# A graph layer and a mixture of experts on one core: the wide-score programs moved to the front of the edge block, and the output weights' parts made in attention's last slot

## The chip, the cores and the metric

The kernel runs on one core of one Trainium2 chip. The metric is the device time in microseconds, the median of several executions; lower is better. TensorE (PE in the profile) multiplies matrices and loads its weights beside that (PEld), VectorE is DVE, ScalarE is ACT, GpSimd is POOL, SyncE is SP. SP, ACT and POOL issue transfers.

## What is computed

The reference, cut to what matters (x is 1250 x 512, there are 20000 edges sorted by target, 8 heads of 64, 8 experts of width 256; everything is float32):

```
def gnn(x, src, dst):                     # 8 heads
    Wx = x @ Ws[h] + Wb[h]
    s = leaky_relu(Wx[dst] @ a_w[h,:64] + Wx[src] @ a_w[h,64:] + a_b[h], 0.2)
    alpha = segment_softmax(s, dst)
    return segment_sum(alpha * Wx[src], dst)
x = x + gnn(layernorm(x))
h = layernorm(layernorm(x)) * ln_g + ln_b
q, k, v = heads(h @ Wq), heads(h @ Wk), heads(h @ Wv)
q, k = l2norm(q) * 8 * qn_g, l2norm(k) * 8 * kn_g
o = softmax(causal(q @ k.T / 8)) @ v
y = o @ Wo
gate = softmax(y @ gate_W + gate_b)
x = x + sum_e gate[e] * (gelu(y @ W1[e] + b1[e]) @ W2[e] + b2[e])
```

## The kernel before

The program is a row of blocks. In a block each engine has its own program, and semaphores join them; at a block's end every engine drains and all five meet at a barrier (`barrier_Pool_Activation_PE_DVE_SP_release` in the lists of instructions) before the next block starts.

- `project_nodes`: layer norm, the products with Ws, the tables of rows and scores in DRAM. Its last work is on POOL: eight indirect gathers (L154) of rows for the first edges.
- `find_maxima`: exact maxima per target, needed only where the scores span more than 50. SP, POOL, DVE and PE load `wide_range` (L571) and branch over the whole body where it is 0 (L572), as it is with these inputs. ACT has no program here. The block's end is L582.
- `sum_edges`: 13 units, 12 of 13 tiles of 128 edges and a tail unit of one tile, which comes second. SP loads the targets and the window of scores (L783, L784), POOL gathers a row per edge (L154, one instruction per tile), DVE makes transposed one-hot rows (L845), PE multiplies them with the scores (L956), DVE makes logits (L861 to L864), ACT the exponentials (L913), DVE weighs the rows (L871), and PE sums them with one-hot matrices that ACT makes (L923, L927) in L969. Before its first one-hot matrix, ACT issues six small column loads (L903, L907). Each engine first loads `passes` (L765). The gathers of a unit wait until the sums of the unit three before are done (`summed`); the tail's and the next unit's wait for nothing.
- `project_heads`: second layer norm, Wq, Wk, Wv, as three products of high and low fp32r parts.
- `attend`: 24 slots, 8 heads by 3 chunks of 512, 512 and 256 queries. For each slot PE makes scores twice, once for the maxima and once transposed (L1602, L1603) in steps `kt` over key tiles; ACT writes exp of each step (L1467), and PE multiplies the last slot's weights with the values (L1618). ACT copies results to `OT` (`results`) for heads 0 to 6. Their sums make a round trip through DRAM (SP's `sums_row`, `weight_sums`, `inverse_row`), and DVE multiplies by the inverses (`divide`, L1522). The last head's three chunks are divided by DVE straight from PSUM (`last_results`, L1531 and L1533).
- `combine_heads`: Wo is split into `Wo_hi` (ACT, L1713) and `Wo_lo` (DVE, L1758). Then come five steps of 256 columns, the middle three as a hardware loop: `part(n)` splits OT (ACT L1716, DVE L1743), `product(n)` makes y in four banks of PSUM (48 matmuls of L1781, read by ACT L1721 and DVE L1750), `gate(n)` is 12 matmuls of L1791 for the gate's logits. Between product(0) and the loop (`between`) ACT splits the gate's weights (L1731) and expert 0's (L1734), DVE makes `gate_lo` (L1755), and PE waits for it.
- `run_experts`: for each expert the hidden layer (L1986), gelu on ACT, the result (L1999), which DVE adds to X times the gate (L1967).

The tile called `rows_then_sums_then_results` in the code is `s_then_sums_then_results` in the profile's names.

## Time and profile before

| what | time |
|---|---|
| median of 3 runs | 897.32 us (897.18 to 900.44) |
| profiled execution | 897.97 us, its span 896.2 us |
| PE busy | 774.5 us, 86% of the span |
| DVE, POOL, ACT busy | 491.6, 361.2, 331.2 us |
| mean granted TensorE clock | 0.938 of full speed |

The span runs from the first to the last instruction of the one core; 1.8 us of the profiled execution lie around it. "Idle before" with an arrow in a row names what released the engine. Instructions that only the engine's sequencer handles (branches, register loads, DRAIN, semaphores) have the engine's name with a q.

### The profile page before, as it was taken

The numbers are of one execution on the slowest core, as the hardware profiler recorded it, in microseconds if no ns is written. First come the engines' busy times: TensorE is split into PE (matmuls) and PEld (weight loads), VectorE is DVE, ScalarE is ACT, GpSimd is POOL, SyncE is SP. The second block draws the span as 40 slices with busy tenths as digits, with TensorE's granted clock in tenths as the row PEclk, the third lists the DMA queues.
The fourth block names the chain that finished last, engine by engine and source line by source line (L and its number), as shares of the span: only waits on it lengthen the run. The fifth ranks groups of instructions, "written<-read, shape, count | busy, mean of one in ns | idle before, by whom it ended". The sixth has DMA issues, their size and how long they took to land. (4 is left out here: it accounts for less than half of the span.)

```text
span 896.2 us, 12251 instructions
## 1 busy us (share of the span) xinstructions
PE 774.5 (86%) x4089; PEld 620.1 (69%) x4089; DVE 491.6 (55%) x890; ACT 331.2 (37%) x706; POOL 361.2 (40%) x363
## 2 busy tenths in 40 slices
PE   4950898878786699986999999996999999999998
PEld 3630676766675478864677767775876888888886
DVE  5880677666575877748456666665335233322233
ACT  3421543333331444434454455552441312333221
POOL 1015677777772122006454555520221233443231
PEclk9985799899899799995999999998998999999999
DMA  8526798988984200001000000003030011100003
GB/s 192 193 69 176 233 325 274 302 276 279 309 248 152 96 0 1 0 0 48 1 2 15 16 17 16 16 16 110 1 86 13 1 48 47 47 14 32 0 1 115
DMA packets 53058, 84.84 MB, mean 95 GB/s; under 512 B 22875, under 2 KB 26971, under 8 KB 53008
## 3 DMA queue, kind: packets, MB, share of 16 engines
q0 software_dynamic: 12512, 41.61, 15.0%
q1 hardware_dynamic: 35102, 38.56, 13.7%
q10 hardware_dynamic: 5394, 4.03, 1.5%
q8 instruction: 27, 0.44, 0.2%
q14 instruction: 23, 0.19, 0.1%
HBM read 72.32 MB, written 11.87 MB: 94 GB/s over the span
## 5 line engine op out<-in xcount | busy, mean ns | idle before, releaser
L1967 DVE SCALAR_TENSOR_TENSOR X<-psum,gates,X 128x512 f32<-128x512 f32 x80 | 60.1, 751 | 146.8 <-PE psum L1999 146.8
L969 PE MATMUL psum<-G,onehot 128*128 128x260 f32 x468 | 117.6, 415 | 11.0 <-DVE G L871 11.0
L154 POOL DMA_INDIRECT G<-source_table,sources x109 | 106.0, 973 | 43.5 <-issue 39.5
L969 PEld LDWEIGHTS psum<-G,onehot 128*128 128x128 f32 x468 | 96.3, 208 | 29.4 <-DVE G L871 13.1
L1886 POOL TENSOR_TENSOR hid_lo<-hid,hid_hi 128x1024 fp32r<-128x1024 f32 (+1 forms) x24 | 48.3, 2029 | 136.5 <-ACT hid_hi L1919 136.5
L1916 ACT ACTIVATE hid<-psum,b_col 128x512 f32<-128x512 f32 (+1 forms) x48 | 29.5, 615 | 149.5 <-PE psum L1986 136.2
L1500 DVE TENSOR_REDUCE part_max<-psum 128x1 f32<-128x512 f32 (+1 forms) x112 | 61.5, 581 | 35.5 <-PE psum L1583 25.0
L1602 PE MATMUL psum<-Qs,K_hi 128*128 128x256 f32 (+3 forms) x176 | 75.6, 433 | 3.0 <-ACT PT L1467 2.7
L1583 PE MATMUL psum<-K_hi,Qs 128*128 128x512 f32 (+2 forms) x144 | 66.0, 517 | 8.5 <-DVE part_max L1500 4.7
L1618 PE MATMUL psum<-w_stage,Vs 128*128 128x512 f32 (+1 forms) x192 | 72.4, 473 | 0.1
L871 DVE TENSOR_TENSOR G<-G 128x512 f32<-128x512 f32 x109 | 68.6, 696 | 0.9 <-ACT G L913 0.9
L1467 ACT ACTIVATE w_stage<-psum 128x512 f32<-128x512 f32 (+1 forms) x96 | 43.8, 471 | 57.1 <-PE psum L1603 56.7
L1603 PE MATMUL psum<-queries_maxima,K_lo 128*128 128x256 f32 (+3 forms) x176 | 55.7, 322 | 0.0
L1407 POOL TENSOR_SCALAR_AFFINE_SELECT PT<-PT 128x128 f32<-128x128 f32 x48 | 18.4, 398 | 87.0 <-ACT PT L1467 86.4
L956 PE MATMUL psum<-window_rows,onehot_T 128*128 128x16 bf16 (+1 forms) x471 | 14.0, 170 | 45.0 <-DVE onehot_T L845 45.0
L923 ACT ACTIVATE onehot<-iota_row,relative_targets 128x128 f32<-128x128 f32 x157 | 48.2, 386 | 0.0
L1467 ACT ACTIVATE PT<-psum 128x256 f32<-128x256 f32 (+1 forms) x80 | 30.7, 394 | 47.2 <-PE psum L1603 47.2
L956 PEld LDWEIGHTS psum<-window_rows,onehot_T 128*128 128x128 bf16 (+1 forms) x471 | 13.0, 97 | 49.1 <-issue 31.6
L1602 PEld LDWEIGHTS psum<-Qs,K_hi 128*128 128x128 f32 x176 | 34.9, 198 | 17.1 <-issue 5.2
L1583 PEld LDWEIGHTS psum<-K_hi,Qs 128*128 128x128 f32 x144 | 29.7, 207 | 23.6 <-DVE part_max L1500 11.2
L1618 PE MATMUL psum<-PT,Vs 128*128 128x256 f32 (+3 forms) x160 | 44.8, 395 | 0.0
L154 POOL DMA_INDIRECT s_then_sums_then_results<-source_table,sources x40 | 38.8, 969 | 12.2 <-issue 12.2
(267 smaller groups left out, 1711.3 us busy)
## 6 DMA issues: line engine op xcount, KB each, us to landing
w_stage<-in_L_ffn_W_dram SPq DMA_DIRECT2D x16, 512.0 KB, 4.6
targets_row<-target_table SPq DMA_DIRECT2D x12, 416.0 KB, 11.5
held<-sums SPq DMA_DIRECT2D x13, 260.0 KB
sums<-flush SPq DMA_DIRECT2D x13, 260.0 KB, 3.8
source_table<-row SPq DMA_DIRECT2D x10, 260.0 KB, 2.1
sums<-zeros ACTq DMA_DIRECT2D x1, 2600.0 KB, 9.5
QT<-inverse_row SPq DMA_DIRECT2D x7, 320.0 KB, 3.7
out_dram<-X SPq DMA_DIRECT2D x4, 512.0 KB
```

What stands on the lines that cost most here:

```text
L154: nc.gpsimd.indirect_dma_start(G[0:ne, t, :], None, source_table, bass.IndirectOffsetOnAxis(ap=sources[0:ne, n:n + 1], axis=0)).then_inc(g ...
L871: nc.vector.tensor_tensor(by_head(G[u % SETS]), by_head(rows_of(u, k)), G[u % SETS][0:ne, t, D:ROW].rearrange("p (h o) -> p h o", o=1).bro ...
L923: last = nc.scalar.activation(onehot[o][0:ne, t, :], iota_row[0:ne, :], ACT.Abs, bias=relative[0:ne, g * TG + t:g * TG + t + 1], scale=-1.0)
L969: last = nc.tensor.matmul(psN[b][i], onehot[o][0:ne, t, :], G[b][0:ne, t, i * HALF:(i + 1) * HALF], start=(t == 0), stop=(t == nt - 1))
L1467: nc.scalar.activation(PT[s % 2][kt][:, lo:hi], psK[n % 2][:, lo:hi], ACT.Exp).then_inc(weighed, 1)
L1500: nc.vector.tensor_reduce(to, region[s % REGIONS][:, 0:k1 - k0], X_AXIS, ALU.max, negate=True).then_inc(maxed, 1)
L1583: last = nc.tensor.matmul(region[s % REGIONS][:, a - k0:e - k0], Q[b][:, i * P:(i + 1) * P], K_hi[b][:, a:e], start=True, stop=not diagonal)
L1602: nc.tensor.matmul(out[:, lo:hi], K_hi[b][:, kt * P:(kt + 1) * P], Q[b][:, columns], start=True, stop=False)
L1603: nc.tensor.matmul(out[:, lo:hi], K_lo[b][:, kt * P:(kt + 1) * P], QM[b][:, columns], start=False, stop=True).then_inc(keyed, 1)
L1618: last = nc.tensor.matmul(psO[s % 2][:, lo:hi], Vs[h % 2][:, kt, :], PT[s % 2][kt][:, lo:hi], start=(kt == 0), stop=(kt == KEYS[c] - 1))
L1886: nc.gpsimd.tensor_tensor(hid_lo[:, :, n0:n1], hid[s][:, :, 0:n1 - n0], hid_hi[:, :, n0:n1].bitcast(F32), ALU.subtract).then_inc(hid_lo_re ...
L1967: nc.vector.scalar_tensor_tensor(X[:, t, :], psE[t % NO][:, :], gates[:, t, bass.ds(e, 1)], X[:, t, :], ALU.mult, ALU.add).then_inc(mixed, 1)
```

## The change

1. `find_maxima` becomes `maxima_of_wide_scores`. It opens no block and returns four programs, which stand at the front of SP's, POOL's, DVE's and PE's programs in the block of `sum_edges`. Its tiles are places in two of the gather buffers. Its body, still branched over with these inputs, gains closing waits.
2. Two tiles `parts_shared` of 128 x 2560 take the place of W_hi's first two tiles, HT_hi[0] and HT_lo[0], the first set of Q, K_hi, QM and K_lo, Wo_hi and Wo_lo, and the second set of expert parts, one after the other.
3. ACT makes `Wo_hi` in four pieces of 128 x 512 in attention's last slot, after its exponentials 1, 3, 5 and 7. DVE makes `Wo_lo` in four pieces after `last_results` of chunk 0 and before `divide(H-2)`.
4. The last head's chunks 1 and 2 are no longer divided in `attend`. They stay in PSUM and are divided in `combine_heads`, 256 columns at a time, in each iteration of the loop before its `part`. ACT waits for `left_divided` there. y moves to banks 0 to 3, the logits to bank 4.
5. PE waits for `gate_lo` in each `gate(n)` and no longer ahead of the loop.

The diff's core:

```diff
-            find_maxima(nc, sem, carrier, psum, ident, wide_range, ...)
-            sum_edges(nc, sem, bank, bases, passes, ...)
+            wide = maxima_of_wide_scores(nc, sem, carrier, psum, ident, wide_range, ...)
+            sum_edges(nc, sem, bank, wide, bases, passes, ...)
...
             @block.sync
             def _(sp):
+                wide_sync(sp)
                 sp.sem_inc(qkv_loaded, 1)
...
+        Q = [first_set[0], sb("Qs1", [P, NP], F32R)]
+        K_hi = [first_set[1], sb("K_hi1", [P, NP], F32R)]
+        QM = [first_set[2], sb("queries_maxima1", [P, NP], F32R)]
+        K_lo = [first_set[3], sb("K_lo1", [P, NP], F32R)]
...
+        WO_STEPS = [1, 3, 5, 7]
...
+                def high_weights(i):
+                    if i == 0:
+                        act.wait_ge(wo_loaded, 16)
+                        act.wait_ge(keyed, NK * (H - 1))
+                    nc.scalar.activation(Wo_hi[:, i, :], Wo_raw[:, i, :], ACT.Copy).then_inc(wo_hi_ready, 1)
...
+                        if s == len(SLOTS) - 1 and kt in WO_STEPS:
+                            high_weights(WO_STEPS.index(kt))
...
+                def low_weights(i):
+                    dve.wait_ge(wo_hi_ready, i + 1)
+                    nc.vector.tensor_tensor(Wo_lo[:, i, :], Wo_raw[:, i, :], Wo_hi[:, i, :].bitcast(F32), ALU.subtract)
...
                 divide(H - 3)
-                last_results(0)
+                last_results()
                 invert_sums(H - 2)
+                for i in range(KC):
+                    low_weights(i)
                 divide(H - 2)
-                last_results(1)
-                last_results(2)
...
+        FIRST_LEFT = 4 * P // STEP
+        results_left = psum[:, 5 * 512:5 * 512 + NP - 4 * P]
...
-        psY, psL = bank[2:6], bank[6]
+        psY, psL = bank[0:4], bank[4]
...
-                act.wait_ge(wo_loaded, 16)
-                nc.scalar.activation(Wo_hi[:, :, :], Wo_raw[:, :, :], ACT.Copy).then_inc(wo_hi_ready, 1)
                 def part(n):
                     cols = bass.ds(n * STEP, STEP)
+                    if not isinstance(n, int):
+                        act.wait_ge(left_divided, n - (FIRST_LEFT - 1))
                     nc.scalar.activation(OT_hi[:, :, cols], OT[:, :, cols], ACT.Copy).then_inc(ot_hi_ready, 1)
...
+                def divide(n):
+                    left = bass.ds((n - FIRST_LEFT) * STEP, STEP)
+                    nc.vector.reciprocal(inverse[LAST, :], results_left[SUMS, left]).then_inc(left_inverted, 1)
+                    dve.wait_ge(left_inverted, n - (FIRST_LEFT - 1))
+                    nc.vector.tensor_tensor(OT[LAST, KC - 1, bass.ds(n * STEP, STEP)], results_left[LAST, left], inverse[LAST, :],
+                                            ALU.mult).then_inc(left_divided, 1)
...
-                dve.wait_ge(wo_hi_ready, 1)
-                nc.vector.tensor_tensor(Wo_lo[:, :, :], Wo_raw[:, :, :], Wo_hi[:, :, :].bitcast(F32),
-                                        ALU.subtract).then_inc(wo_lo_ready, 1)
...
                 def gate(n):
+                    pe.wait_ge(gate_lo_ready, 1)
...
-                in_steps(pe, lambda n: None, product, gate, lambda: pe.wait_ge(gate_lo_ready, 1))
+                in_steps(pe, lambda n: None, product, gate)
```

How the instructions stand. **SP, from the end of the branched-over body to the first load of a base** (L593 and L594 are the body's last transfer), before:

```order
L593 DMA window_table<-window 128x11x52 [waits shifts_ready]
L572 UNCONDITIONAL_BRANCH [waits shifts_stored]
L774 UNCONDITIONAL_BRANCH [waits barrier_Pool_Activation_PE_DVE_SP_release]
L765 TENSOR_LOAD passes
L765 ISA x2
L766 UNCONDITIONAL_BRANCH
L766 ISA
L771 TENSOR_LOAD bases
```

and with the change:

```order
L594 DMA window_table<-window 128x11x52 [waits shifts_ready]
L575 UNCONDITIONAL_BRANCH [waits shifts_stored]
L769 TENSOR_LOAD passes
L769 ISA x2
L770 UNCONDITIONAL_BRANCH
L770 ISA
L775 TENSOR_LOAD bases
```

The barrier between the body's end and the load of `passes` is gone. POOL, DVE and PE stand the same way. ACT loses a barrier too, and has no branch.

**ACT, attention's last slot and what follows it** (`w_stage2` and `PT1_4` to `PT1_9` take the exponentials of key tiles 0 to 9), before:

```order
L1467 ACTIVATE w_stage2<-psum 128x256 [waits keyed] x4
L1467 ACTIVATE PT1_4<-psum 128x256 [waits keyed]
L1467 ACTIVATE PT1_5<-psum 128x256 [waits keyed]
L1467 ACTIVATE PT1_6<-psum 128x256 [waits keyed]
L1467 ACTIVATE PT1_7<-psum 128x256 [waits keyed]
L1467 ACTIVATE PT1_8<-psum 128x256 [waits keyed]
L1467 ACTIVATE PT1_9<-psum 128x128 [waits keyed]
L1359 UNCONDITIONAL_BRANCH
L1710 UNCONDITIONAL_BRANCH [waits barrier_Pool_Activation_PE_DVE_SP_release]
L1713 ACTIVATE Wo_hi<-weights_ahead 128x2048 [waits wo_loaded]
L1716 ACTIVATE OT_hi<-rows_then_sums_then_results 128x4x256 x2
```

and with the change, up to the last exponential, which is followed by the barrier and at once by the OT_hi copies:

```order
L1486 ACTIVATE w_stage2<-psum 128x256 [waits keyed] x2
L1472 ACTIVATE parts_shared0<-weights_ahead 128x512 [waits keyed,wo_loaded]
L1486 ACTIVATE w_stage2<-psum 128x256 [waits keyed] x2
L1472 ACTIVATE parts_shared0<-weights_ahead 128x512
L1486 ACTIVATE PT1_4<-psum 128x256 [waits keyed]
L1486 ACTIVATE PT1_5<-psum 128x256 [waits keyed]
L1472 ACTIVATE parts_shared0<-weights_ahead 128x512
L1486 ACTIVATE PT1_6<-psum 128x256 [waits keyed]
L1486 ACTIVATE PT1_7<-psum 128x256 [waits keyed]
L1472 ACTIVATE parts_shared0<-weights_ahead 128x512
L1486 ACTIVATE PT1_8<-psum 128x256 [waits keyed]
L1486 ACTIVATE PT1_9<-psum 128x128 [waits keyed]
```

Four copies into `parts_shared0`, which is Wo_hi now, stand between exponentials.

**DVE, from the sums of head 6 to the first subtractions of the next block** (QT holds inverses here), before:

```order
L1517 RECIPROCAL weight_sums<-weight_sums 128x10 [waits sums_compact]
L1522 TENSOR_TENSOR rows_then_sums_then_results<-rows_then_sums_then_results,QT 64x1280 [waits inverse_spread]
L1531 RECIPROCAL QT<-psum 64x512 [waits o_read,attended]
L1533 TENSOR_TENSOR rows_then_sums_then_results<-psum,QT 64x512 [waits last_inverted]
L1531 RECIPROCAL QT<-psum 64x256 [waits o_read,attended]
L1533 TENSOR_TENSOR rows_then_sums_then_results<-psum,QT 64x256 [waits last_inverted]
L1359 UNCONDITIONAL_BRANCH
L1738 UNCONDITIONAL_BRANCH [waits barrier_Pool_Activation_PE_DVE_SP_release]
L1758 TENSOR_TENSOR Wo_lo<-weights_ahead,Wo_hi 128x2048 [waits wo_hi_ready]
L1743 TENSOR_TENSOR OT_lo<-rows_then_sums_then_results,OT_hi 128x4x256 [waits ot_hi_ready] x2
```

and with the change:

```order
L1538 RECIPROCAL weight_sums<-weight_sums 128x10 [waits sums_compact]
L1556 TENSOR_TENSOR parts_shared1<-weights_ahead,parts_shared0 128x512 [waits wo_hi_ready] x4
L1543 TENSOR_TENSOR rows_then_sums_then_results<-rows_then_sums_then_results,QT 64x1280 [waits inverse_spread]
L1372 UNCONDITIONAL_BRANCH
L1765 UNCONDITIONAL_BRANCH [waits barrier_Pool_Activation_PE_DVE_SP_release]
L1779 TENSOR_TENSOR OT_lo<-rows_then_sums_then_results,OT_hi 128x4x256 [waits ot_hi_ready] x2
L1786 TENSOR_TENSOR yT_lo<-psum,yT_hi 128x256 [waits y_hi_ready] x4
L1791 TENSOR_TENSOR gate_lo<-gate_weights,gate_hi 128x32 [waits gate_hi_ready]
```

The two divisions of the last head have left, and Wo_lo (`parts_shared1`) has moved ahead of the wait for `inverse_spread`. The divisions come back inside the loop of `combine_heads` on DVE, 256 columns in each iteration, ahead of its OT_lo:

```order
L1713 UNCONDITIONAL_BRANCH
L1713 ISA
L1769 RECIPROCAL last_inverse<-psum 64x256
L1771 ISA [waits left_inverted]
L1771 ISA
L1771 TENSOR_TENSOR rows_then_sums_then_results<-psum,last_inverse 64x256
L1778 REGISTER_ALU
L1779 ISA [waits ot_hi_ready]
L1779 TENSOR_TENSOR OT_lo<-rows_then_sums_then_results,OT_hi 128x4x256
```

## Rows read from the trace of the kernel before

**Rows 1.** Page, part 1: busy time, share of the span, instructions.
```profile
PE 774.5 (86%) x4089; PEld 620.1 (69%) x4089; DVE 491.6 (55%) x890; ACT 331.2 (37%) x706; POOL 361.2 (40%) x363
```

**Rows 2.** L275, first block's end: engine, op, ns min/median/max, start.
```profile
L275 POOLq DRAIN  x1: 10267/10267/10267, 67.2 to 67.2; - x1
L275 ACTq EVENT_SEMAPHORE  x1: 17/17/17, 77.6 to 77.6; - x1
```

**Rows 3.** L572 and L765: the branch over the maxima, the load of passes.
```profile
L572 POOLq COMPARE_BRANCH  x1: 53/53/53, 78.4 to 78.4; - x1
L572 PEldq COMPARE_BRANCH  x1: 370/370/370, 78.6 to 78.6; - x1
...
L765 POOLq TENSOR_LOAD <-passes x1: 307/307/307, 79.3 to 79.3; - x1
```

**Rows 4.** Timeline 60 to 112: start, us, engine, line, op, [idle before].
```profile
79.35 0.40 ACTq L903 DMA_DIRECT2D ln_g_col<-in_L_ffn_ln_g_dram  x1
...
81.21 0.94 POOL L154 DMA_INDIRECT G<-source_table,sources  x1 [6.94 <-issue]
...
90.32 0.20 DVE L864 TENSOR_SCALAR shifted<-logit 128x64 f32<-128x64 f32 x1
...
92.18 0.24 ACT L913 ACTIVATE G<-shifted 128x64 f32<-128x64 f32 x1
...
93.20 14.60 PE L969 MATMUL psum<-G,onehot 128*128 128x260 f32 x52 [2.03 <-DVE G L871]
...
108.61 0.94 POOL L154 DMA_INDIRECT G<-source_table,sources  x1 [4.00 <-PE psum L969]
```

**Rows 5.** Timeline 600 to 665, attention's last slot into the output projection.
```profile
602.40 0.38 ACT L1467 ACTIVATE w_stage<-psum 128x256 f32<-128x256 f32 x1 [0.71 <-PE psum L1603]
...
609.41 1.48 DVE L1522 TENSOR_TENSOR s_then_sums_then_results<-s_then_sums_then_results,QT 64x1280 f32<-64x1280 f32 x1 [5.12 <-DMA QT<-inverse_row]
...
610.41 2.54 PE L1618 MATMUL psum<-PT,Vs 128*128 128x256 f32 x12
...
616.89 0.43 DVE L1533 TENSOR_TENSOR s_then_sums_then_results<-psum,QT 64x256 f32<-64x256 f32 x1
...
617.62 1.91 ACT L1713 ACTIVATE Wo_hi<-weights_ahead 128x2048 fp32r<-128x2048 f32 x1 [9.09 <-PEq L1359]
...
619.44 1.99 ACT L1716 ACTIVATE OT_hi<-s_then_sums_then_results 128x1024 fp32r<-128x1024 f32 x2
...
620.58 1.19 PE L1781 MATMUL psum<-OT_hi,Wo_hi 128*128 128x256 f32 x4 [7.62 <-ACT OT_hi L1716]
...
630.29 0.77 PE L1781 MATMUL psum<-OT_hi,Wo_hi 128*128 x4 [1.42 <-DVE gate_lo L1755]
```

**Rows 6.** L1359, end of the attention block, TensorE.
```profile
L1359 PEldq DRAIN  x1: 3865/3865/3865, 609.1 to 609.1; - x1
```

**Rows 7.** Windows: stretch, length, busy (x) by engine, granted clock, DMA.
```profile
617.00:620.00 3.00, 0.00 (x0) 0.00 (x0) 0.76 (x2) 2.38 (x2) 0.00 (x0) 0.67 0.14 12
...
620.50:628.90 8.40, 8.15 (x48) 7.48 (x48) 4.90 (x6) 2.08 (x4) 0.00 (x0) 0.74 0.67 239
628.90:630.20 1.30, 0.00 (x0) 0.00 (x0) 0.52 (x2) 1.29 (x3) 0.00 (x0) 1.00 0.00 0
...
637.40:644.50 7.10, 7.10 (x62) 6.77 (x61) 2.79 (x6) 2.89 (x6) 0.00 (x0) 1.00 0.00 0
```

**Rows 8.** Single lines; the last is L1701, the expert weights' loads.
```profile
L1073 ACT ACTIVATE qkv_HT_hi<-qkv_HT x10: 629/632/634, 297.5 to 382.3; 128x512 fp32r<-128x512 f32 x10
...
L1157 DVE TENSOR_TENSOR qkv_HT_lo<-qkv_HT,qkv_HT_hi x10: 691/693/695, 298.2 to 383.0; 128x512 fp32r<-128x512 f32 x10
...
L1531 DVE RECIPROCAL QT<-psum x3: 1750/3348/3351, 600.0 to 615.1; 64x512 f32<-64x512 f32 x2, 64x256 f32<-64x256 f32 x1
...
DMA to landing us min/median/max: 4.3/5.6/6.8
```

**Rows 9.** Chain that ended last, from 662.19 on: share by line.
```profile
by line: PE psum L1999 12.5%; PE psum L1986 12.3%; DVE X L1961 0.3%; PE psum L2015 0.2%; DVE gatesT L1958 0.2%; PE psum L2008 0.1%; DVE X L1967 0.1%; PE psum L1975 0.1%; issue 0.0%
```

276 lines of the change are left out of this document (139 added, 137 removed).

## The prediction

> **What bounds the kernel now.** I read the page's shares first, then the chain that ended last, then the timeline at the two places that the change touches, with the sequencers' own instructions (drains, branches, register loads) beside it, and last the windows for the clock. PE is busy 86% of the span and no other engine over 55% [rows 1]. The chain that ended last is nearly all PE in the experts, from 662 us to the end [rows 9]. The change leaves the order of that stage alone, so the stage keeps its length, and what is gained ahead of it should reach the end whole. Two places ahead of it are not PE at work. One is the entry into the edge sums, where POOL stands still for 6.94 us between two gathers [rows 4]. The other is the stretch from attention's last matmul to the steady loop of the output projection, where PE waits 7.62 us for ACT's OT_hi and 1.42 us for `gate_lo` [rows 5].
>
> **Part 1, the barrier at the edge sums.** The first block ends when POOL's drain ends, 67.2 + 10.27 = 77.5, and the barrier lets go at 77.6 [rows 2]. The change doesn't touch that. Then POOL's branch over the maxima ends at 78.45, PE's later (78.6 + 0.37 = 78.97), and only after the barrier that waits for all does POOL load `passes`, at 79.3 [rows 3]. Without it POOL goes on at 78.45: 0.8 us earlier. SP stands the same way, with the same 0.8. ACT has no branch. It would issue its first column load right behind the barrier at 77.6 where it now does so at 79.35 [rows 2, 4], so ACT moves by 1.7.
>
> Which of the two counts? The first unit's logits are ready at 90.32 + 0.20 = 90.52, but ACT reads them only at 92.18, with no idle time shown ahead of it: it was busy with its one-hot matrices, which follow its loads [rows 4]. So ACT is late by 1.66. Moved by 1.7 it is done at 90.5, and the logits, moved by 0.8, are ready at 89.7. ACT stays last, and the first weighed tile, PE's sums of unit 0 (93.20, 14.60 us long), and POOL's gather that waits for them (108.61, after 4.00 us idle) all move by ACT's 1.7. POOL reaches that wait at 104.6, 4 us early, so its own 0.8 doesn't matter. Behind it POOL's gathers follow each other without a wait and carry the stage, so the shift stays. The bounds: 0.8, if something that moves only with SP or POOL is last, and 1.7. I take **1.65**, nearest to the row at which ACT was seen to be late.
>
> The Trainium skill speaks against this part: "NRT & Kernel Launch", section "Instruction fetch mechanics", says that a taken branch whose target isn't in the fetched window stalls the engine for a fetch, and here the load of `passes` now comes right behind such a branch. The trace has the same jump with the same length: 53 ns on POOL and 370 ns on PE [rows 3], so a stall of 0.3 us at most shows, and ACT, which is last, has no jump. By the rule the sum would shrink only if SP or DVE stalled for more than the 0.8 us by which they are ahead.
>
> **Part 2, attention's end.** DVE has work until 616.89 + 0.43 = 617.32, and ACT starts the next block 0.30 later, at 617.62. PE's last matmuls end at 610.41 + 2.54 = 612.95 [rows 5], and its drain at 609.1 + 3.87 = 612.97 [rows 6]. What DVE does in the end is `divide(H-2)`, which waits for a transfer until 609.41 and takes 1.48, and then two divisions of the last head, from 610.9 to 617.32. These leave the block. What comes in must not be late itself:
> - DVE's four Wo_lo pieces are of the shape of L1157's 0.69 us each [rows 8], 2.8 in all. They fall into the 5.12 us in which DVE waits for the transfer before 609.41 [rows 5], and the last of them waits for ACT's last piece, made at about 607.8 (exponential 3 starts at 602.40 [rows 5], four more at 1.1 each, 0.38 and then 0.63), so it ends at 608.5. Nothing is late. If that cover were gone, DVE would end at 613.7 at worst instead of 610.9, and the barrier would be 0.7 later.
> - ACT's four Wo_hi pieces are like L1073's 0.63 us [rows 8]. They stand between exponentials of 0.38 us ahead of which ACT sits idle for 0.71, released by PE [rows 5], one every 1.1 us. A piece fits into that idle time, or at the chunk's start, where they come closer, delays the next one by up to 0.4. PE needs an exponential only two steps on (two banks take turns), so that is hidden. Bounds: nothing, and 4 x 0.4 = 1.6 if PE waited each time.
>
> So DVE is ready at 610.9 and PE ends last: the barrier follows 612.97, and ACT's OT_hi starts 0.26 after it (0.30 between DVE's end and ACT's start now, 0.26 of it behind the drain), at about 613.25.
>
> **Part 3, the start of the output projection.** Now Wo_hi takes 1.91 us, then OT_hi's first half is done and PE starts at 620.58, 1.14 after ACT began it at 619.44 [rows 5]. With the change OT_hi is first: 613.25 + 1.14 = 614.4. PE starts **6.2 us** earlier.
>
> Then the clock. PE was idle from 612.95 to 620.58, the granted clock fell to a mean of 0.67 between 617 and 620 (the lower of its levels, 1.2 GHz, for most of that), and product(0)'s 48 matmuls took 620.58 to 628.9 at a mean of 0.74 [rows 7]. With the change PE's gap is 1.4 us. A gap of the same length, 628.9 to 630.2, with PE idle all through, shows 1.00 [rows 7], so PE should stay at 2.4 GHz. An iteration of the loop at that clock is 48 + 12 = 60 matmuls; 62 in 7.10 us [rows 7] make 0.115 to 0.118 each, so 48 take 5.7. Added is a wait of about 0.3 for OT_lo: it can start when PE does, and takes about 1.2 (twice the 0.69 of half its size [rows 8] is a bound, 1.4), while PE has 8 matmuls or 0.95 us ahead of it. So 8.3 becomes 6.0: **2.3 us**. If the clock fell all the same, only the two old waits for Wo_lo and OT_lo would go, about 0.4.
>
> **Part 4, the wait for `gate_lo`.** PE idles from 628.9 to 630.29. Now it goes straight into the loop, and gate(0), 5.7 us later, finds `gate_lo` made. I take **1.2** of the 1.42 [rows 5], since entering the loop isn't free; bounds 0.9 and 1.42.
>
> **Part 5, what the loop gets.** In each of three iterations DVE makes a reciprocal of 64 x 256 (1.75, the least in L1531 [rows 8]) and a product (0.43 [rows 5]), and ACT's OT_hi waits for them. What is queued behind that wait on ACT are the four copies of y, and PE waits for y's banks. DVE's circle: 2.2, OT_hi 1.0 (half of 1.99 [rows 5]), OT_lo 1.2 and four low parts of y at some 0.43 (as the product of the same width), 6.1 to 6.4 us, against PE's 7.1. So PE stays the bound, by 0.7. The first iteration is the tight one: product(0) ends at 614.4 + 6.0 = 620.4, ACT copies the last y (0.4), then the gate's weights (0.2 at a guess) and expert 0's (two of OT_hi's size, 2.0), to 623.1; DVE's division ends at about 624.0; OT_hi 625.1; the first copy of y and its low part 626.9. PE wants that bank after product(1) and gate(0), at 620.4 + 7.1 = 627.5. 0.6 us are left. Expert 0's loads are issued from about 614.2 on, behind two small ones, and land 4.3 to 6.8 us after issue [rows 8], by 621; ACT wants them at 621.1. Taken at nothing, with a bound of 2.
>
> **The sum.** 1.65 + 6.2 + 2.3 + 1.2 = 11.35. Nothing is added on PE's path. The profiled execution, 897.97, becomes 886.6. It stands 0.65 over the median of the runs, 897.32, so the median becomes **886.0**.
>
> **Rivals.**
> - *The edge stage gives only 0.8.* SP's transfers for targets or POOL's gathers could be what is last, for they compete with ACT's column loads, which now come earlier. Against: ACT's 1.66 of lateness in the rows. Time 886.9. Chance 0.15.
> - *The loop's new chain binds.* The 0.6 us of part 5 is thin, and late expert weights or a slow division would use it up. Each of three iterations could lose up to 1, the first up to 2: 887.5 to 889. Chance 0.13.
> - *The clock falls in the short gap or shortly behind it.* Part 3's 2.3 becomes 0.4: 888. Against: the window of 1.3 us at 1.00. Chance 0.07.
> - *It doesn't do what it says.* A wait that the rows don't show (ACT's pieces in the last slot holding PE, or the barrier meeting something other than PE) takes back over half: 892.8 or more, near 894. Chance 0.03.
> - *Slower than before.* If PE were held at 1.2 GHz through the whole projection, its 35 us of matmuls at 2.4 GHz would take 70, and the time would be 886.0 + 2.3 + 35 = 923. From about 23 us at the lower level (half of each is lost, 11.4 in all) the gain is gone. Against: the mean of 0.74 over product(0) is about 4.4 us of the 8.4 at the lower level, and behind it the rows show 1.00 [rows 7]. Chance 0.02.
> - The forecast itself has the other 0.60, within 885 to 887.
>
> **How the numbers follow.** The range takes in the forecast, the edge rival, the loop rival and the clock rival: 884.8 to 889.0; its lower end stands 1.2 below the forecast for a `gate_lo` wait that goes whole (0.2), and for an OT_lo that costs no wait (0.3), with 0.7 left for the start of the other stages' clock changes. 0.5% is 4.5 us, about what a measurement of this kernel can tell from no change, so faster is below 892.8: 0.95. Within 0.5%: 0.03. Slower: 0.02.
>
> **What would show it.** The first gather behind the G_ahead gathers at 80.4 instead of 81.21, ACT's first column load at 77.7, and the gather after POOL's 4 us stop at 106.9 show part 1; 107.8 there would be the rival. The barrier at attention's end following PE's drain and not DVE's, with PE idle 1.4 us instead of 7.62, shows parts 2 and 3; the granted clock at 1.00 all through product(0), the 2.3. No idle time at the loop's first matmul shows part 4. Part 5 holds if PE has no wait for DVE's yT_lo or ACT's OT_hi in the loop. I would be wrong if PE's matmuls in attention's last slot had waits for the exponentials, or if the experts' stage had another length than before.

## The result, and the profile after

The changed kernel takes **890.36 us** (median of 6 runs, 887.58 to 891.18), the kernel before in the same comparison 897.25 (6 runs, 895.98 to 900.44): a ratio of 0.9912, 95% interval 0.9889 to 0.9935. The two medians lie 6.9 us apart. The ratio is that of the means and says 7.9 us, 5.8 to 10.0 by its interval. The prediction was 886.0 with a range of 884.8 to 889.0. The profiled execution took 891.06 (span 889.3), against 897.97 (span 896.2) before.

Page, part 1, of the kernel after (answers to [rows 1]): PE's share went from 86% to 87% because the span is shorter; its busy time is 1.4 us more.

```profile
PE 775.9 (87%) x4089; PEld 619.2 (70%) x4089; DVE 493.3 (55%) x895; ACT 331.8 (37%) x709; POOL 361.7 (41%) x363
```

To see where the gain went, read each stage from one barrier to the next. ACT's semaphore event at a block's end line tells when the barrier let go. The kernel before (its first block's is in [rows 2]; the first number after the durations is the start):

```profile
L773 ACTq EVENT_SEMAPHORE  x1: 17/17/17, 288.3 to 288.3; - x1
...
L1025 ACTq EVENT_SEMAPHORE  x1: 17/17/17, 402.6 to 402.6; - x1
...
L1694 ACTq EVENT_SEMAPHORE  x1: 17/17/17, 662.1 to 662.1; - x1
```

The kernel after, the same ends, with the drains that set attention's (answers to [rows 2] and [rows 6]):

```profile
L281 ACTq EVENT_SEMAPHORE  x1: 17/17/17, 78.8 to 78.8; - x1
...
L777 ACTq EVENT_SEMAPHORE  x1: 17/17/17, 288.8 to 288.8; - x1
...
L1034 ACTq EVENT_SEMAPHORE  x1: 17/17/17, 404.1 to 404.1; - x1
...
L1372 PEldq DRAIN  x1: 3865/3865/3865, 611.3 to 611.3; - x1
L1372 DVEq DRAIN  x1: 1517/1517/1517, 611.8 to 611.8; - x1
L1372 ACTq EVENT_SEMAPHORE  x1: 17/17/17, 615.3 to 615.3; - x1
...
L1721 ACTq EVENT_SEMAPHORE  x1: 17/17/17, 655.6 to 655.6; - x1
```

| stretch | before | after | gain |
|---|---|---|---|
| first block | 77.6 | 78.8 | -1.2 |
| edge sums, from the first barrier | 210.7 | 210.0 | 0.7 |
| heads' projection | 114.3 | 115.3 | -1.0 |
| attention, to the end of PE's drain | 210.4 | 211.1 | -0.7 |
| from there to the experts' barrier | 49.1 | 40.4 | 8.7 |
| experts, to the span's end | 234.1 | 233.7 | 0.4 |

PE's drain ends at 615.2, DVE's at 613.3: PE sets attention's barrier now, where DVE did (617.4 against 613.0). One profile of each kernel can't tell which of the small terms are chance; the experiments' profiles can.

Timeline of the kernel after, 78 to 112 us (answers to [rows 4]):

```profile
78.84 0.40 ACTq L911 DMA_DIRECT2D ln_g_col<-in_L_ffn_ln_g_dram  x1
...
81.70 0.95 POOL L160 DMA_INDIRECT G<-source_table,sources  x1 [6.20 <-issue]
...
83.10 0.42 SPq L789 DMA_DIRECT2D targets_row<-target_table  x1
...
89.43 0.65 DVE L853 TENSOR_SCALAR onehot_T<-targets_row,window_rows 128x1664 bf16<-128x1664 f16 x1 [21.38 <-DMA targets_row<-target_table]
...
90.24 0.84 ACT L935 ACTIVATE onehot<-onehot 128x768 f32<-128x768 f32 x1
...
92.76 0.26 ACT L921 ACTIVATE G<-shifted 128x64 f32<-128x64 f32 x1 [1.68 <-DVE shifted L872]
...
93.80 14.05 PE L978 MATMUL psum<-G,onehot 128*128 128x260 f32 x52 [0.51 <-DVE G L879]
...
108.65 0.95 POOL L160 DMA_INDIRECT G<-source_table,sources  x1 [3.41 <-PE psum L978]
```

ACT's loads start 0.04 behind the barrier, as predicted, and its one-hot matrices are done at 91.08. But now it waits 1.68 us for the logits. SP issued the first targets at 83.10, and DVE could use them at 89.43, 6.3 us later. Before it was 82.58 and 87.41, 4.8 us. (This is what "landed" means below: DVE's start on the targets, counted from their issue. DVE needs the window of scores too, which SP issues beside them.)

Timeline of the kernel after, 600 to 657 us (answers to [rows 5]):

```profile
603.16 0.62 ACT L1472 ACTIVATE parts_shared<-weights_ahead 128x512 fp32r<-128x512 f32 x1
...
606.75 0.38 ACT L1486 ACTIVATE PT<-psum 128x256 f32<-128x256 f32 x1 [0.71 <-PE psum L1626]
...
611.74 1.48 DVE L1543 TENSOR_TENSOR s_then_sums_then_results<-s_then_sums_then_results,QT 64x1280 f32<-64x1280 f32 x1 [1.18 <-DMA QT<-inverse_row]
...
612.58 2.54 PE L1641 MATMUL psum<-PT,Vs 128*128 128x256 f32 x12
...
615.42 2.01 ACT L1743 ACTIVATE OT_hi<-s_then_sums_then_results 128x1024 fp32r<-128x1024 f32 x2 [4.73 <-PEq L1372]
...
616.53 1.22 PE L1810 MATMUL psum<-OT_hi,parts_shared 128*128 128x256 f32 x8 [1.41 <-ACT OT_hi L1743]
...
624.41 4.76 POOL L1734 TENSOR_TENSOR expert_first_lo<-w_stage,expert_first_hi 128x1024 fp32r<-128x1024 f32 x2 [13.36 <-ACT expert_first_hi L1761]
...
627.68 2.58 DVE L1779 TENSOR_TENSOR OT_lo<-s_then_sums_then_results,OT_hi  x1 [1.37 <-ACT OT_hi L1743]
...
628.44 0.62 PE L1821 MATMUL psum<-yT_hi,gate_hi 128*8 x4
...
630.29 1.42 DVE L1786 TENSOR_TENSOR yT_lo<-psum,yT_hi 128x256 f32 x4
...
630.86 1.23 PE L1810 MATMUL psum<-OT_hi,parts_shared 128*128 x8 [0.87 <-DVE yT_lo L1786]
```

PE is idle 1.41 us at the barrier instead of 7.62. product(0) starts at 616.53 and product(1) at 622.68, 6.15 later, with no wait for `gate_lo`. Then, at product(2), comes a wait that was not there before: 0.87 us for `yT_lo`, behind an OT_lo that took 2.58.

Windows of the kernel after (columns as in [rows 7]); the granted clock is at its higher level throughout:

```profile
616.50:622.70 6.20, 6.12 (x49) 5.92 (x50) 3.63 (x5) 2.08 (x4) 0.00 (x0) 1.00 0.88 288
622.70:628.40 5.70, 5.70 (x50) 5.70 (x49) 3.42 (x5) 4.28 (x8) 3.98 (x2) 1.00 0.16 61
628.40:630.90 2.50, 1.63 (x15) 1.03 (x13) 2.47 (x3) 0.85 (x2) 0.78 (x1) 1.00 0.00 0
```

### The profile page after: what moved, and what is told of

Same layout as the page of the kernel before. It is cut to its first block and busy times, and to the rows that moved or that the text cites. A ratio compares the mean times of both kernels' runs of the same rounds, so it can differ in the third digit from the quotient of the medians.

```text
span 889.3 us, 12262 instructions
## 1 busy us (share of the span) xinstructions
PE 775.9 (87%) x4089; PEld 619.2 (70%) x4089; DVE 493.3 (55%) x895; ACT 331.8 (37%) x709; POOL 361.7 (41%) x363
## 3 DMA queue, kind: packets, MB, share of 16 engines
q0 software_dynamic: 12512, 41.61, 15.2%
## 5 line engine op out<-in xcount | busy, mean ns | idle before, releaser
L978 PE MATMUL psum<-G,onehot 128*128 128x260 f32 x468 | 115.8, 410 | 10.5 <-DVE G L879 10.5
L978 PEld LDWEIGHTS psum<-G,onehot 128*128 128x128 f32 x468 | 94.4, 204 | 28.9 <-DVE G L879 13.0
L965 PEld LDWEIGHTS psum<-window_rows,onehot_T 128*128 128x128 bf16 (+1 forms) x471 | 13.2, 97 | 47.6 <-issue 32.2
L978 PE MATMUL psum<-s_then_sums_then_results,onehot 128*128 128x260 f32 (+1 forms) x160 | 38.6, 399 | 5.7 <-DVE s_then_sums_then_results L879 5.7
L2029 PE MATMUL psum<-parts_shared,hid_hi 128*128 128x512 f32 x160 | 42.9, 390 | 0.0
L1606 PE MATMUL psum<-parts_shared 128*128 128x512 f32 (+2 forms) x72 | 34.0, 533 | 8.3 <-DVE part_max L1521 4.6
L2016 PE MATMUL psum<-yT_hi,parts_shared 128*128 128x512 f32 (+1 forms) x192 | 40.6, 354 | 0.0
L978 PEld LDWEIGHTS psum<-s_then_sums_then_results,onehot 128*128 128x128 f32 (+1 forms) x160 | 31.0, 197 | 11.8 <-DVE s_then_sums_then_results L879 7.0
```

What stands on the lines that cost most here:

```text
L978: last = nc.tensor.matmul(psN[b][i], onehot[o][0:ne, t, :], G[b][0:ne, t, i * HALF:(i + 1) * HALF], start=(t == 0), stop=(t == nt - 1))
L1606: last = nc.tensor.matmul(region[s % REGIONS][:, a - k0:e - k0], Q[b][:, i * P:(i + 1) * P], K_hi[b][:, a:e], start=True, stop=not diagonal)
L2016: last = nc.tensor.matmul(psH[(FC * s + f) % NB][:, 0:n1 - n0], w[:, c, f * P:(f + 1) * P], y[:, c, n0:n1], start=(i == 0 and c == 0), sto ...
L2029: last = nc.tensor.matmul(psE[t % NO][:, :], h[:, f, rows], w[:, f, :], start=(i == 0 and f == 0), stop=(i == 2 and f == FC - 1))
```

## The experiments

Ratios are to the kernel before on the same chip, with 95% intervals; they are good to 0.1 to 0.3%. Sizes of a microsecond are read from the traces, stage by stage. "First sums" is the time from the first barrier to PE's first sums of unit 0: 15.6 before, 15.0 after.

### Part 1 alone, and the rest alone

`front_only` is the kernel before with the new `maxima_of_wide_scores` and `sum_edges`; `rest_only` is the changed kernel with the old two:

```
-            wide = maxima_of_wide_scores(...)
-            sum_edges(nc, sem, bank, wide, ...)
+            find_maxima(...)
+            sum_edges(nc, sem, bank, ...)
```

> Part 1 alone: the kernel before, with the maxima's programs at the front of the block that sums edges and nothing else changed. Theory A (the logits became last, because the transfer of the first unit's targets landed 6.3 us after its issue instead of 4.8): the first unit's sums start 14.9 to 15.1 us behind the first block's barrier, not 15.6 as before and not 13.9 as my prediction says, and the gain is 0.7 to 1.2 us, 896.3. Rival B (my prediction; the late landing was chance): sums start at 13.9 to 14.0, ACT's exponential with no idle time ahead, gain 1.65, 895.6. Both: the projection of heads keeps its 114.3 us from barrier to barrier and four of its 512-column matmuls keep their pitch of 0.91 us (228 ns each), if the slower pitch after (0.93, 232 ns) comes from the shared tiles; a pitch of 232 ns here would say that it is chance.

> Parts 2 to 5 alone: the changed kernel with the maxima in a block of their own again. Theory A (the loss in the heads' projection and in attention comes from the new placement of tiles): projection of heads 115.2 to 115.5 us from barrier to barrier with a matmul pitch of 232 ns, attention from its barrier to TensorE's drain 211 or more; TensorE waits again 0.8 to 0.9 us for yT_lo at the second product of the loop; time 0.7 to 1.2 over the changed kernel, 891.3. Rival B (chance): 114.3 us with a pitch of 228 ns, attention's matmuls done 210.4 us behind its barrier, and the wait 0.87 us is there all the same.

`front_only`: 896.15, ratio 0.9980 (0.9967 to 0.9993), so 1.8 us, 0.6 to 3.0. First sums at 14.5, with 1.12 us idle ahead of ACT's exponential. Heads' projection 114.6, pitch 229 ns (the distance of two starts, mean over the matmuls that follow each other without a pause). The first sums lie 0.4 ahead of theory A's earliest and 0.5 behind rival B's latest, and the idle time speaks for A; the run's interval holds the gain of either.

`rest_only`: 889.85, ratio 0.990 (0.988 to 0.992). First sums at 15.8. Heads' projection 114.9, under theory A's 115.2 to 115.5, but the pitch is its 232. PE's drain to the experts' barrier 40.3, with the wait for yT_lo at 0.87.

So the entry of the output projection and its loss are fixed things, and so is the slower pitch: it goes with the tiles, as that stage's program is the same in both. Timelines of `front_only` and, behind it, of `rest_only`:

```profile
91.68 0.26 ACT L917 ACTIVATE G<-shifted 128x64 f32<-128x64 f32 x1 [1.12 <-DVE shifted L868]
...
92.77 13.85 PE L974 MATMUL psum<-G,onehot 128*128 128x260 f32 x52 [0.35 <-DVE G L875]
```

```profile
92.80 0.26 ACT L918 ACTIVATE G<-shifted 128x64 f32<-128x64 f32 x1 [0.32 <-DVE shifted L869]
...
93.83 13.14 PE L974 MATMUL psum<-G,onehot 128*128 128x260 f32 x52 [0.72 <-DVE G L876]
```

Their first barriers let go at 78.3 and 78.0. In `rest_only`, whose entry is that of before, ACT waits for the logits as well: the targets landed 6.5 us after issue. That ACT was last by 1.66 in the profile that I read hung on the 4.8 us of that one execution.

### The changed kernel once more

> The changed kernel once more, for its spread and a second profile. Theory A (my sum missed three fixed costs: about 0.7 in the edge sums, 1.0 in the loop behind GpSimd, 0.7 in the heads' projection): heads' projection 115.1 to 115.4 us from barrier to barrier with matmuls 232 ns apart, the wait of 0.87 us for yT_lo again, the first unit's sums 14.9 to 15.1 us behind the first barrier, time 8 to 9 us under the kernel before on the same chip. Rival B (the profile of the changed kernel was an unlucky one): some of these back at the values of before (114.3, 228 ns, no wait, 13.9), gain 11.

889.17, ratio 0.9911 (0.9885 to 0.9937): 8.8 us under the kernel before by the medians of this comparison, 8.0 by the ratio. All three fixed terms are there again: first sums 14.6 (0.3 under what was expected), heads 115.4 at 232 ns, the wait for yT_lo 0.89. Attention to PE's drain is 210.1, not 211.1: that 0.7 was chance. In 15 profiles with the new attention it lies between 209.7 and 211.3, mean 210.4, in the three with the old one between 210.1 and 210.4.

### GpSimd's low parts held back

```
             def _(pool):
+                pool.wait_ge(ot_lo_ready, NS)
                 for w in range(2):
                     pool.wait_ge(weights_hi, w + 1)
```

> The changed kernel, with GpSimd's low parts of expert 0's weights held back until VectorE has made the last OT_lo, so that the two engines don't work at once in the loop's first iteration. Theory A (OT_lo of the first iteration took 2.58 us instead of 1.23 since it met GpSimd's 4.76 us of work): it takes 1.2 to 1.3, TensorE has no wait ahead of product(2), the stage is 0.85 to 1.0 shorter (39.4 instead of 40.3 us from barrier to barrier), time 889.5. Rival B (VectorE's chain itself is too long, or OT_lo is slow for its own reasons): OT_lo stays at 2.5, the wait of 0.87 stays, time as the changed kernel, 890.4. If GpSimd's pieces became late for the experts, the experts' stage would start with a wait; they should end at about 648, 8 us ahead of their use.

889.25, ratio 0.9893 (0.9875 to 0.9910). The stretch from PE's drain to the experts' barrier is 39.2, not 40.4. Timeline of `pool_late`: OT_lo takes 1.22, and PE's next product follows without a wait.

```profile
625.68 1.22 DVE L1780 TENSOR_TENSOR OT_lo<-s_then_sums_then_results,OT_hi  x1 [1.37 <-ACT OT_hi L1744]
...
627.83 1.12 PE L1811 MATMUL psum<-OT_hi,parts_shared 128*128 x8
```

Theory A holds: the loss in the loop is VectorE standing still while GpSimd finishes an instruction. In the kernel after, GpSimd's two pieces run from 624.41 to 629.17. OT_lo starts at 627.68 and ends 1.09 behind 629.17. The trace of before had the same meeting with the other side waiting, and I had not read it. Timeline of the kernel before:

```profile
630.44 5.76 POOL L1707 TENSOR_TENSOR expert_first_lo<-w_stage,expert_first_hi 128x1024 fp32r<-128x1024 f32 x2 [21.55 <-ACT expert_first_hi L1734]
...
632.44 1.48 DVE L1743 TENSOR_TENSOR OT_lo<-s_then_sums_then_results,OT_hi  x1 [2.59 <-ACT OT_hi L1716]
...
639.51 1.23 DVE L1743 TENSOR_TENSOR OT_lo<-s_then_sums_then_results,OT_hi  x1 [2.10 <-ACT OT_hi L1716]
```

GpSimd paid 1.0 there (5.76 instead of 4.76), and VectorE 0.25. The Trainium skill, "SBUF — State Buffer", section "SBUF: two separate sides", describes it: a VectorE instruction with two inputs in SBUF and a GpSimd instruction that reads SBUF need one shared pair of ports, whichever starts first keeps it for its whole instruction, and the other blocks. The two traces agree: in the kernel after, OT_lo takes 1.49 us until GpSimd's instruction ends and then 1.09 of its own.

### ACT's columns in the first block

The six column loads leave `sum_edges` and stand behind `act.wait_ge(added, 32)` in `project_nodes`:

```
                 act.wait_ge(added, 32)
+                for col, vec in ((g_col, ln_g), (b_col, ln_b)):
+                    act.dma_start(col[:, :], vec.rearrange("(c p) -> p c", p=P), ...)
+                ...
```

> The changed kernel, with ACT's six loads of columns (1376 small packets) moved from the front of the edge sums to the end of ACT's program in the first block, where ACT waits from 61 us on. Theory A (these packets made the first unit's targets land late): targets land 4.8 us or less after issue, ACT's one-hot matrices are done 3 us or more before they are needed, the first unit's sums start 13.0 to 13.6 us behind the first barrier instead of 15.0, and the gain is 1.4 to 2.0 more, 888.7. Rival B (GpSimd's gathers, which start 1.4 us ahead of the transfer, make it late): landing stays at 6.0 to 6.5, sums start at 15.0, time as the changed kernel, 890.4.

891.11, ratio 0.9916 (0.9897 to 0.9935). The targets land 5.7 us after issue and first sums are at 14.05; in `best` below, with the same loads, 6.3 and 14.95. So ACT's packets are not what makes the targets late: theory A fell. Whether GpSimd's gathers are, as rival B says, no run tests. Nor did the stage gain, with 210.2: at its end PE waited 1.88 us for the last unit's rows, and its last sums ran partly at the lower clock level. Timeline and windows of `columns_early`:

```profile
278.94 5.46 PE L979 MATMUL psum<-G,onehot 128*128 128x260 f32 x16 [1.88 <-DVE G L889]
```

```profile
274.00:278.00 4.00, 3.07 (x15) 2.31 (x13) 1.27 (x5) 0.06 (x1) 0.00 (x0) 1.00 0.63 208
278.00:281.00 3.00, 2.06 (x8) 1.73 (x9) 2.50 (x4) 0.17 (x1) 0.00 (x0) 0.88 0.03 10
281.00:284.50 3.50, 3.41 (x10) 2.39 (x8) 0.00 (x0) 0.00 (x0) 0.00 (x0) 0.61 0.00 0
```

The same 16 matmuls took 5.46 again behind 2.34 us idle in `wo_in_combine` and 2.22 in `targets_first`, but 3.77, at a granted clock of 1.00, behind 2.22 in `best3` and 2.17 in `best2` and `shifted`. These 1.7 us are about half of the edge stage's spread (207.8 to 211.2 us over the profiles of kernels with part 1); the other half I have not explained.

### Half of the entry undone, either half

`wo_in_combine` makes the parts of Wo at the start of the projection again, in one piece each; `divisions_back` makes the last head's two divisions in attention again:

```
+                act.wait_ge(wo_loaded, 16)
+                nc.scalar.activation(Wo_hi[:, :, :], Wo_raw[:, :, :], ACT.Copy).then_inc(wo_made, 1)
                 in_steps(act, part, product, gate, first_weights)
```

```
                 divide(H - 2)
+                last_results(1)
+                last_results(2)
```

> The changed kernel with the parts of Wo made at the start of the output projection again (in one piece of 1.91 us on ACT, ahead of OT_hi, and one of 2.28 on VectorE), and the last head's divisions still in the loop: half of the entry's change undone. TensorE is idle for 1.41 + 1.91 = 3.3 us there. If the clock falls in a gap of that length as it did in 7.62 us, product(0) takes some 8 us instead of 6.15 and the time is the changed kernel's plus 1.9 + 0.5 (Wo_lo waited for) + 1.8, 4.2 in all; if it stays at 2.4 GHz, plus 2.4. The prediction's split of 6.2 (1.91 of it from Wo_hi) stands in either case if the gap is 3.3.

> The changed kernel with the last head's two remaining divisions at the end of attention on VectorE again (6.4 us), none in the loop; Wo's parts stay early: the other half of the entry's change undone. VectorE ends 6.4 us behind the 1.48 us of its last division but one, 4.3 us behind TensorE, so TensorE is idle for 5.9 to 6.1 us instead of 1.41 (4.6 more); the clock falls as in 7.62 us, and product(0) takes 7.9 to 8.4 instead of 6.15 (1.8 to 2.2 more). The wait of 0.87 us for yT_lo in the loop goes, as VectorE has less to do there (0.9 to 1.1 less). Time 5.3 to 5.9 over the changed kernel. If the wait stays, GpSimd alone makes it, without the divisions: 6.4 to 6.8 over.

`wo_in_combine`: 892.44, ratio 0.9936 (0.9919 to 0.9954); PE idle 3.21 us, product(0) 8.33 instead of 6.15 (0.64 of it waiting for Wo_lo), drain to barrier 44.3, 3.9 more. `divisions_back`: 894.27, ratio 0.9962 (0.9949 to 0.9975); PE idle 5.96, product(0) 7.30, drain to barrier 44.9, 4.5 more. Its wait for yT_lo is gone, which gives some 1.2 back: without the divisions in the loop, OT_lo and GpSimd meet as in the kernel before (1.49 and 5.75 us). The first came out near its falling-clock case (4.2), the second under its 5.3 to 5.9. There some 3.3 us of product(0) ran at the lower level (windows 620.4 to 622.4 at 0.50, 622.4 to 624.4 at 0.61), against about 4.4 before the change. Windows of `wo_in_combine`:

```profile
614.80:616.80 2.00, 0.01 (x1) 0.01 (x1) 0.97 (x1) 2.00 (x3) 0.00 (x0) 1.00 0.53 56
616.80:618.80 2.00, 1.36 (x7) 1.15 (x8) 2.00 (x2) 0.89 (x1) 0.00 (x0) 0.79 1.03 362
618.80:620.80 2.00, 2.00 (x10) 1.79 (x10) 1.59 (x2) 0.23 (x1) 0.00 (x0) 0.50 1.05 363
```

So undoing either half costs 3.9 or 4.5 us in the trace. Of that, 1.5 and 1.15 are what product(0) took longer apart from its wait for Wo_lo, an estimate of the clock's part, which is paid as long as either gap stays.

### The first unit's targets issued first

```
-                    base = fetch(p, 0)
-                    for u in range(SETS):
+                    load(p, 0)
+                    base = fetch(p, 0)
+                    for u in range(1, SETS):
                         load(p, u)
```

and in `load` the targets' transfer ahead of the window's.

> The changed kernel, with SyncE issuing the first unit's targets ahead of its window and of the fetch of held sums, so 1.2 us earlier. Theory A (since the change the transfer of the targets is what is last at the entry; it lands 5.9 to 6.3 us after its issue, whatever ACT does): the first unit's sums start 13.3 to 13.8 us behind the first barrier instead of 14.3 to 15.0, and 0.9 to 1.2 us is gained in the stage if its end isn't held up by the clock: 888 to 889 where the changed kernel stands at 889.5. Rival B (the landing is set by what else moves at that time, GpSimd's gathers above all, not by the issue): sums start where they did.

887.70, ratio 0.9895 (0.9878 to 0.9912). The targets are issued 2.55 us behind the first barrier instead of 4.3, and DVE can start 5.0 us later; the window of scores, issued behind them now, is what the profile puts that wait down to. First sums at 13.2, and no idle time ahead of ACT's exponential: ACT is last again. So it was SP's two loads, taken together, that were last in the changed kernel. Timeline of `targets_first`:

```profile
86.13 0.65 DVE L854 TENSOR_SCALAR onehot_T<-targets_row,window_rows 128x1664 bf16<-128x1664 f16 x1 [18.14 <-DMA window_rows<-window_table]
...
90.81 0.24 ACT L922 ACTIVATE G<-shifted 128x64 f32<-128x64 f32 x1
```

### Why the heads' matmuls got slower

`heads_order` moves two other tiles (`Hn`) ahead of the weights' parts, so these stand 4096 bytes further up. `rows_swapped` puts the parts of odd rows, not even ones, into the shared tiles:

```
-        HT_hi = [first_rows[0], sb("qkv_HT_hi1", [P, KC, P], F32R)]
+        HT_hi = [sb("qkv_HT_hi0", [P, KC, P], F32R), first_rows[0]]
```

> The changed kernel with the two tiles Hn of the heads' projection allocated ahead of the weights' parts, so that Wqkv_hi2 and the three Wqkv_lo stand 4096 bytes further up each partition, at addresses that they or their neighbours had before (178400, 186592, 194784, 202976). Theory A (the slower pitch comes from the weights' addresses, 4096 bytes off a step of 8192): the matmuls with these tiles go back from 232 to 228 or 229 ns, the stage from 115.2 to about 114.7. Rival B (it comes from something else in the sharing): 232 ns and 115.2 us stay.

> The changed kernel with the parts of the transposed rows exchanged in the heads' projection: those of odd rows stand in the shared tiles and those of even rows in tiles of their own. Theory A (matmuls are 5 ns slower where their stationary tile stands in the shared tiles): the pattern of pitches changes sides; for the second matrix now 233, 233, 233 ns (even rows) against 233, 229, 227 (odd rows), then the other way round. Rival B (it hangs on the weights' place, or on what VectorE and ACT do at that moment): the pattern stays as it is, and so do the mean of 232 ns and the 115.3 us of the stage.

`heads_order`: 889.56, ratio 0.9908 (0.9891 to 0.9926); 115.3 us and 232 ns stay, theory A fell. `rows_swapped`: 890.34, ratio 0.9928 (0.9910 to 0.9947); the second matrix now has 232, 230, 227 ns on even rows and 233, 233, 234 on odd ones, the sides exchanged. So the slowness goes with the tile that an operand stands in. The shared tiles begin at multiples of 64 bytes in each partition, all others of that stage 32 bytes off one, because seven small tiles stand ahead of them. That gave three more kernels: `aligned` and `before_aligned` put 32 unused bytes ahead of the weights' parts, `shifted` 32 ahead of the shared tiles and 32 behind them.

```
+        spacer = sb("spacer", [P, 8])
         W_hi = high_parts + [sb("Wqkv_hi2", [P, KC, D], F32R)]
```

> The changed kernel with 32 unused bytes in each partition ahead of the heads' weights, so that every tile of that stage begins at a multiple of 64 bytes, as the shared tiles do; nothing else moves. Theory A (a matmul of 512 columns is slower where its two operands' tiles are not both at the same place within 64 bytes, and tiles at 32 are a little slower than tiles at 0): the mean pitch goes from 231.9 to 227 or 228 ns, as in the experts' stage, where all tiles begin at multiples of 64 (226.8), and the stage from 115.3 to 113.8 or 114.2 us from barrier to barrier. Rival B (the shared tiles are slow for where they are, far from the others): 232 ns and 115.3 us stay.

> The changed kernel with 32 unused bytes ahead of the shared tiles and 32 behind them: now these begin 32 bytes off a multiple of 64, and so do the other tiles of the heads' projection, while in the experts' stage the shared tiles (those of odd experts) stand at 32 and all others at 0. Theory A (operands at different places within 64 bytes make it slow): heads back to about 229 ns and 114.4 us, as before the change; in the experts' stage the matmuls with shared tiles go from 226.7 to some 232 ns, 1056 / 2 of them, 2 to 3 us lost. Rival B: heads stay at 232 ns, experts at 226.7.

> The kernel before with the same 32 bytes ahead of the heads' weights, so that all tiles of the stage begin at multiples of 64 bytes instead of 32 off them. Theory A: mean pitch from 229.0 to 227 ns, stage from 114.3 to 113.6 or 114.0. Rival B (what was slow was the mixture alone): 229 ns stay.

| kernel | shared tiles, others of the heads (bytes mod 64) | pitch, heads | stage | experts, shared tiles' pitch | experts |
|---|---|---|---|---|---|
| before | none, 32 | 229.0 | 114.3 | none | 234.1 |
| after | 0, 32 | 231.9 | 115.3 | 226.9 | 233.7 |
| `aligned` | 0, 0 | 228.4 | 114.5 | 226.9 | 233.7 |
| `shifted` | 32, 32 | 228.6 | 114.6 | 233.4 | 235.9 |
| `before_aligned` | none, 0 | 228.4 | 114.6 | none | 233.9 |

Theory A holds for both stages: they are slower where operands' tiles begin at different places within 64 bytes. It is plain in the experts. Their tiles all begin at multiples of 64; with the shared ones shifted, their matmuls, and theirs alone, went from 227 to 233 ns, 6 ns more. In the heads' projection the places mix from one group of matmuls to the next, and the price does not fall on single matmuls so cleanly: in the kernel after, those with unlike places stand 232.4 to 233.0 ns apart, but those with like ones 230.8 to 231.4, where they take 228.4 to 229.0 when the whole stage is alike. Why they are slowed too is open. That both stand at 32 costs next to nothing (229.0 against 228.4), so in `before_aligned` its rival B stands, and `aligned` at 114.5 gained 0.3 less than expected. One line of `shifted` for each case, by source (ns min/median/max):

```profile
L2031 PE MATMUL psum<-parts_shared,hid_hi x160: 393/396/403, 703.6 to 883.2; 128*128 128x512 f32 x160
...
L2031 PE MATMUL psum<-expert_first_lo,hid_hi x80: 389/389/628, 674.9 to 855.2; 128*128 128x512 f32 x80
```

The three took 889.88, 890.55 and 898.92, ratios 0.9911 (0.9883 to 0.9939), 0.9921 (0.9896 to 0.9946) and 1.0003 (0.9989 to 1.0018): 0.7 us is too little for the time of a whole run to show.

### The versions that put the findings together

> The changed kernel with all three: GpSimd's low parts held back, ACT's columns loaded in the first block, and Hn ahead of the weights' parts. If the gains add: 1.1 in the projection's loop, 0.9 at the entry of the edge sums (which the clock at its end may take back, as in the run with the columns alone), 0 to 0.5 in the heads: 1.1 to 2.5 under the changed kernel on the same chip, near 888.

`best` is `pool_late`, `columns_early` and `heads_order` in one: 889.74, ratio 0.9909 (0.9889 to 0.9929). The loop's 1.2 us came, the heads' didn't, and its heads' projection took 116.7 in the profile, since the granted clock fell there once more than elsewhere. It missed the 888 that was expected, with no gain that a run could show. Windows of `best` and, behind it, of the same stretch of `after_again`:

```profile
307.70:317.70 10.00, 8.03 (x31) 6.17 (x30) 7.75 (x15) 5.73 (x14) 1.03 (x1) 0.83 0.01 2
```

```profile
306.30:316.30 10.00, 8.20 (x38) 6.41 (x37) 7.74 (x15) 5.68 (x14) 1.03 (x1) 1.00 0.01 2
```

> The changed kernel with the two edits that the runs so far speak for: GpSimd's low parts held back (1.1 us) and the targets issued first (about 1.0): 2.1 us under the changed kernel if they add, some 887.5; the projection's stage 39.1 us from barrier to barrier, the sums 13.3 to 13.8 us behind the first barrier.

`best2` is `pool_late` and `targets_first`: 887.91, ratio 0.9899 (0.9886 to 0.9913); first sums 13.3, drain to barrier 39.2. Both gains are there in the trace.

> The changed kernel with all that the runs speak for: the 32 bytes (1.2 us if theory A of the run with them holds), GpSimd's low parts held back (1.1), the first unit's targets first (0.9), and ACT's columns in the first block, since with the targets first ACT is last again (sums at 13.2 us behind the first barrier; now 11.4 to 12.5, another 0.7 to 1.8). Together 3.9 to 5 us under the changed kernel if the end of the edge sums takes nothing back: 885 to 886 where the changed kernel stands at 889.5.

`best3` is `pool_late`, `targets_first`, `columns_early` and `aligned`: **885.49**, ratio 0.9866 (0.9835 to 0.9896), the fastest of all, 12.9 us under the kernel before in the same comparison by the medians (12.0 by the ratio) and 4.4 under `aligned` there. First sums at 11.1, heads 114.6, drain to barrier 39.2. With the targets first, ACT's earlier loads do count.

## Why the prediction missed

The parts of it, with what all profiles together show:

- **The entry of the output projection, parts 2 and 3: right.** Predicted: PE sets the barrier; it starts 6.2 us earlier behind a gap of 1.4; product(0) takes 6.0 at the full clock. Measured: 6.21, 1.41, 6.15, and a granted clock of 1.00. The pieces of Wo hold nobody: PE's pitch in the last slot is 1.09 as before, and ACT's idle time shrank instead. ACT's last piece was made 5.3 us ahead of PE's last matmul's end, as worked out (607.8 against 612.95), and DVE's last low piece ended 1.2 us before its next work.
- **Part 4, `gate_lo`: right, a little more.** The whole 1.42 went; 1.2 was taken. Together with part 3 the start of product(0) to that of product(1) went from 9.71 to 6.15, 3.56 where 3.5 was predicted.
- **Part 1, the edge sums: its size was wrong.** The step "ACT stays last, and the first weighed tile ... move by ACT's 1.7" failed. ACT moved by 1.7, but the logits moved by SP's 0.7 and became last, since the targets landed 5.9 to 6.4 us after issue in ten profiles with the new entry, and after 4.8, 5.2 and 6.5 in three with the old one. The 4.8 was the quickest of all. First sums came at 15.5 to 15.8 in three profiles with the old entry and at 14.3 to 15.2, mean 14.7, in ten with the new one: 0.95 instead of 1.65. This was the first rival, worth 0.8, though not for its reason, that ACT's earlier loads would delay SP's. That the 0.95 lasts to the stage's end is not shown: the whole stage took 209.0 to 210.7 with the old entry and 207.9 to 211.2 with the new one (means 209.7 and 209.1), and `front_only` as a whole gained 0.6 to 3.0. The fetch stall that I had weighed against this part does not show: SP and POOL gained 0.7 of their 0.8.
- **Part 5, the loop: wrong.** "Taken at nothing" was 1.07: from product(1)'s start to the experts' barrier 31.8 became 32.9, 0.87 of it the wait for yT_lo. I had added up DVE's, ACT's and PE's times and found 0.6 us of slack, which is about right (with GpSimd held back there is no wait), but left out the fourth engine, whose work the change moved onto DVE's. This was the second rival, under another cause than I named.
- **What no part spoke of: 0.7 in the heads' projection.** I took the sharing of tiles for a change of memory without a price. The stage takes 114.3 to 114.6 where its operands' tiles begin alike within 64 bytes (six profiles) and 114.9 to 115.7 where not (eleven, without `best`).

The sum with these sizes: 0.95 + 6.2 + 3.56 - 1.07 - 0.7 = 8.9 instead of 11.35, so 897.97 - 8.9 - 0.65 = 888.4. By their ratios the two comparisons of the changed kernel gave 7.9 and 8.0 us (by the medians 6.9 and 8.8), each with an interval of some 2 us either way, so the 8.9 lies within both. Between 888.4 and the 890.36 of the first I found no further fixed term; the first block (77.3 to 79.1 us in 18 profiles, 77.6 for the kernel before) and the end of the edge sums vary by as much.

The range failed for a reason of its own. I treated the rivals as alternatives, each priced from 886.0. They were independent costs, all on one side, and two of them came at once, with a third beside them. 886.0 + 0.7 + 1.07 + 0.7 is 888.5, at the range's edge before any spread.

## What to carry to other kernels

Which engine is last at a meeting point may hang on how long one transfer took in one execution: before a shift is booked in full, ask what the others' lateness would be with that transfer at its usual length. When work moves in time, look at all engines that are busy where it lands, above all VectorE against GpSimd: a meeting that one side pays for unnoticed can turn round and be paid by the critical one. And small costs that can each occur add up; a range takes their sum, not the largest.
